# First layer: softplus parts summed by TensorE in PSUM, delta*u on VectorE, and the sequences of ScalarE and TensorE rewritten

### What does this kernel compute?

```python
def _mamba(xn, W_in, conv_w, conv_b, W_xproj, W_dt, b_dt, A_log, D, W_out):
    xz = xn @ W_in.T
    xin, z = jnp.split(xz, 2, axis=-1)
    xc = <depthwise convolution of xin over 4 positions> + conv_b
    u = jax.nn.silu(jnp.swapaxes(xc, 1, 2))
    dt, Bm, Cm = jnp.split(u @ W_xproj.T, [dt_rank, dt_rank + d_state], axis=-1)
    delta = jax.nn.softplus(dt @ W_dt.T + b_dt)
    A = -jnp.exp(A_log)

    def step(h, xs):
        d_t, B_t, C_t, u_t = xs
        dA = jnp.exp(d_t[..., None] * A)
        h = dA * h + (d_t * u_t)[..., None] * B_t[:, None, :]
        y = jnp.einsum('bdn,bn->bd', h, C_t)
        return (h, y)
    ...
    y = jnp.swapaxes(ys, 0, 1) + u * D
    y = y * jax.nn.silu(z)
    return y @ W_out.T

# layer 0, with a layer norm inside
x = x + _L0_conv_ref(_gn(x), ...)
# layer 1: three 1x1 layers to 16 features, then at each of 128 depths four 1x1 layers of 17, 32, 32 and 16 inputs
x = x + _L1_conv_ref(_gn(x), ...)
```

### What does the change do?

v's positive part is made by ScalarE (Relu, into the tile of delta), beside the logarithm. TensorE adds the two parts with an identity matrix into the PSUM banks of v (`sum_softplus`, four products of 128x128 by 128x512). ScalarE copies the sum to delta's tile (`keep_delta`), and VectorE multiplies the banks by u (`step_u`, after the first even scan of a tile in place of `soften` ahead of it); GpSimd no longer has `step_u`. ScalarE's decays of an even unit are issued two pairs ahead and behind the odd ones. TensorE makes the step size before the replication of B and the sums of units 4 and 5, and other steps change places. Four tiles for the second layer's features take the place of two.

```diff
--- before.py
+++ after.py
@@ -180,7 +180,7 @@
         f1 = [[over(64 + 2 * i + a, 1) for a in range(2)] for i in range(2)]
         f2 = [over(68 + i, 1) for i in range(2)]
         ob = [over(70 + i, 1) for i in range(2)]
-        xs = [[over(84 - 4 * i + j, 1) for j in range(4)] for i in range(2)]
+        xs = [[over(k + j, 1) for j in range(4)] for k in (80, 84, 0, 4)]
 
 
         ps = ctx.enter_context(nc.psum_tensor("ps", [P, 8, L], F32))
@@ -193,7 +193,7 @@
         s_dve1, s_pe1 = sem("s_dve_second_setup"), sem("s_pe_second_setup")
         s_x0 = [sem(f"s_x_first{i}") for i in range(PIECES)]
         s_x = [sem(f"s_x_loaded{i}") for i in range(XR)]
-        s_xs = [[sem(f"s_features_loaded{i}{j}") for j in range(4)] for i in range(2)]
+        s_xs = [[sem(f"s_features_loaded{i}{j}") for j in range(4)] for i in range(4)]
         s_x1 = [sem(f"s_x1_stored{i}") for i in range(XR)]
 
         s_st, s_mv, s_gm, s_dev = sem("s_stats"), sem("s_mean_var"), sem("s_group_mean"), sem("s_dev")
@@ -208,6 +208,7 @@
         s_z, s_sz, s_cv, s_u = sem("s_z"), sem("s_silu_z"), sem("s_conv"), sem("s_u")
         s_xd, s_rows, s_dt = sem("s_c_dt_b_product"), sem("s_rows_copied"), sem("s_dt")
         s_sp, s_del, s_du = sem("s_softplus_steps"), sem("s_delta"), sem("s_delta_u")
+        s_spd = sem("s_softplus_summed")
         s_cd, s_dd, s_ud = sem("s_c_stored"), sem("s_delta_stored"), sem("s_delta_u_stored")
         s_cr = [sem(f"s_c_replicated{i}") for i in range(2)]
         s_dr = [sem(f"s_delta_replicated{i}") for i in range(2)]
@@ -261,7 +262,8 @@
 
         def feature_tile(f, j):
 
-            return xs[f % 2][j], s_xs[f % 2][j], 16 * ((f + 1) // 2)
+            at = f - 1 if f <= GQ else (f - 1) % 2
+            return xs[at][j], s_xs[at][j], 16 if f <= GQ else 16 * ((f - 1) // 2)
 
         def feature_source(f, j):
 
@@ -352,12 +354,18 @@
                     k = feature_source(f, j)
                     place, stored = ring(k)
                     sp.wait_ge(s_x1[place], stored)
+                    if f in (3, 4):
+
+                        sp.wait_ge(s_p, 2 * PAIRS * NT)
+                        sp.wait_ge(s_po, PAIRS * NT)
                     if f < 3:
 
                         sp.wait_ge(s_dA, PAIRS * (NT - 1) + 2 * f)
                         sp.wait_ge(s_dAo, 4 * (PAIRS * (NT - 1) + 2 * f))
 
-                    since(sp, s_f1, 2 * (f - 3) + j // 2 + 1 if f > 2 else 0)
+                    if f > GQ:
+                        before = f - 4 if f < GQ + 3 else f - 2
+                        sp.wait_ge(s_f1, 2 * (before - 1) + j // 2 + 1)
                     tile, loaded, _ = feature_tile(f, j)
                     sp.dma_start(tile, out[:, k * L:(k + 1) * L]).then_inc(loaded, 16)
 
@@ -367,8 +375,11 @@
                 if real(i + 1):
                     store_wide(i + 1, delta, delta_d, s_del, s_dd, s_dr)
                     store_wide(i + 1, du, du_d, s_du, s_ud, s_ur)
+                    if i == -1:
+                        replicate_delta(0, 0)
                     replicate_du(i + 1, 0)
-                    replicate_delta(i + 1, 0)
+                    if i >= 0:
+                        replicate_delta(i + 1, 0)
                 if i == -1:
                     replicate_c(0, 0)
                     replicate_odd_b(0, 0)
@@ -390,14 +401,14 @@
                     store_rows_of(i + 2, B_ROW, b_d, s_bd, s_bo)
                     store_rows_of(i + 2, 0, c_d, s_cd, s_cr)
                 if i == NT - 1:
-                    for f in range(1, 3):
+                    for f in range(1, GQ + 1):
                         load_features(f)
 
             for n in range(XR - 1):
                 load_x(n)
             for i in range(-2, NT + 1):
                 layer0(i)
-            for f in range(3, GQ * SETS + 1):
+            for f in range(GQ + 1, GQ * SETS + 1):
                 load_features(f)
 
             for par in range(2):
@@ -443,6 +454,7 @@
                     pe.wait_ge(s_nb, 2)
 
                 since(pe, s_del, n)
+                since(pe, s_du, n)
                 mm(wk[:, 0, :], cen[:, :], xr[place], start=True, stop=True).then_inc(s_cen, 1)
 
             def variance(n):
@@ -470,7 +482,7 @@
                 pe.wait_ge(s_u, 2 * n + h)
                 if h == 0:
 
-                    since(pe, s_p, 2 * (PAIRS * (n - 2) + 3) if real(n - 2) else 0)
+                    since(pe, s_p, 2 * (PAIRS * (n - 2) + 3) if real(n - 2) else 2 * n)
                 mm(z_ps[h], w_z[:, h * P:(h + 1) * P], xnf[n % 2][:, TAPS - 1:], start=True, stop=True).then_inc(s_z, 1)
 
             def c_dt_b(n):
@@ -486,12 +498,19 @@
                     m = mm(wk[:, h, :], w_dt[:, h, :], rows[n % 2], start=True, stop=True)
                 m.then_inc(s_dt, 1)
 
+            def sum_softplus(n):
+                pe.wait_ge(s_sp, 4 * n + 4)
+                for h in range(2):
+                    mm(wk[:, h, :], idn[:, :], delta[:, h, :], start=True, stop=False)
+                    m = mm(wk[:, h, :], idn[:, :], soft[:, h, :], start=False, stop=True)
+                m.then_inc(s_spd, 1)
+
             def replicate_b(n, p):
                 pe.wait_ge(s_rows, n + 1)
 
                 since(pe, s_p, 2 * (PAIRS * n + p))
                 if p == 0 and n == 0:
-                    pe.wait_ge(s_sz, 2 * n + 3)
+                    pe.wait_ge(s_sz, 1)
                 if p == 3 and real(n + 2):
                     pe.wait_ge(s_sz, 2 * (n + 2) + 1)
                 _, g = unit(2 * p)
@@ -521,6 +540,7 @@
                     pe.wait_ge(s_xn, n + 4)
                 elif real(n + 2):
                     pe.wait_ge(s_del, n + 3)
+                    pe.wait_ge(s_du, n + 3)
                 else:
                     pe.wait_ge(s_res, n)
                 for h in range(2):
@@ -529,29 +549,34 @@
                 mm(wk[:, 0, :], idn[:, :], xr[ring(n)[0]], start=False, stop=True).then_inc(s_o, 1)
 
             def layer0(i):
+                if real(i + 1):
+                    sum_softplus(i + 1)
+                if i == -1:
+
+                    pe.wait_ge(s_dve1, 5)
+                    replicate_b(0, 0)
                 if real(i):
                     replicate_b(i, 1)
                 if real(i - 1):
                     add_states(i - 1, 6)
+                    add_states(i - 1, 7)
                 if real(i + 2):
                     center_it(i + 2)
-                if real(i - 1):
-                    add_states(i - 1, 7)
                 if real(i + 2):
                     variance(i + 2)
                 if i == -2:
                     prepare_second()
 
                 if real(i):
+                    replicate_b(i, 2)
                     open_sums(i, 0)
-                    replicate_b(i, 2)
                 if real(i - 1):
                     project_out(i - 1)
+                if real(i + 2):
+                    conv(i + 2, 1)
                 if real(i):
                     add_states(i, 0)
                     add_states(i, 1)
-                if real(i + 2):
-                    conv(i + 2, 1)
 
                 if real(i + 2):
                     conv(i + 2, 0)
@@ -566,20 +591,17 @@
                 if real(i):
                     replicate_b(i, 3)
 
+                if real(i + 2):
+                    c_dt_b(i + 2)
                 if real(i):
                     open_sums(i, 1)
                 if real(i + 2):
-                    c_dt_b(i + 2)
-                if i == -1:
-
-                    pe.wait_ge(s_dve1, 5)
-                if real(i + 1):
+                    step_size(i + 2)
+                if i >= 0 and real(i + 1):
                     replicate_b(i + 1, 0)
                 if real(i):
                     add_states(i, 4)
                     add_states(i, 5)
-                if real(i + 2):
-                    step_size(i + 2)
 
             def first_layer(f, pair):
                 for j in (2 * pair, 2 * pair + 1):
@@ -767,10 +789,17 @@
 
                 since(act, s_ud, 16 * n)
                 A(soft, wk, ACT.Abs).then_inc(s_sp, 1)
-                act.wait_ge(s_sp, 3 * n + 1)
+
+                since(act, s_dd, 16 * n)
+                A(delta, wk, ACT.Relu).then_inc(s_sp, 1)
+                act.wait_ge(s_sp, 4 * n + 1)
                 A(soft, soft, ACT.Exp, scale=-1.0).then_inc(s_sp, 1)
-                act.wait_ge(s_sp, 3 * n + 2)
+                act.wait_ge(s_sp, 4 * n + 3)
                 A(soft, soft, ACT.Ln, bias=onec[:, :]).then_inc(s_sp, 1)
+
+            def keep_delta(n):
+                act.wait_ge(s_spd, n + 1)
+                A(delta, wk, ACT.Copy).then_inc(s_del, 1)
 
             def skip(n, half):
                 act.wait_ge(s_open, 2 * n + half + 1)
@@ -804,37 +833,43 @@
 
             def layer0(i):
                 for p in range(PAIRS):
-                    if real(i) and p < PAIRS - 1:
-                        decay(i, p + 1)
-                    if real(i + 1) and p == PAIRS - 1:
-                        decay(i + 1, 0)
```

(65 more changed lines are left out.)

### Where does the old version spend its time?

How to read it: one execution, slowest core, us unless ns; L and a number is a source line. 1 busy time by engine, 2 the same in 40 slices (tenths; PEclk the granted TensorE clock), 3 DMA queues, 4 the chain that set the end, 5 groups by cost and what they waited for, 6 DMA issues and landing times. The chain is left out here.

```text
span 2275.6 us, 29479 instructions; the slowest of 8 cores (2249.6 to 2275.6 us)
## 1 busy us (share of the span) xinstructions
PE 1660.5 (73%) x10396; PEld 456.0 (20%) x10396; DVE 1949.9 (86%) x1650; ACT 1518.0 (67%) x2255; POOL 1684.3 (74%) x462
## 2 busy tenths in 40 slices
PE   2766777766767667776767766677755699999998
PEld 1212222222212122222212222222211111211111
DVE  4299999999999999999999999999999477676663
ACT  1466666666666666666666666666664299998886
POOL 2199999999999999999999999999999100000000
PEclk9878888888788888888888888788876799998887
DMA  6555665555655656665556655566653311000001
GB/s 197 141 126 135 149 145 140 136 131 144 145 147 140 158 131 146 144 145 139 130 137 153 147 139 149 141 144 148 142 131 84 103 28 21 11 12 11 11 11 15
DMA packets 146946, 261.95 MB, mean 115 GB/s; under 512 B 21648, under 2 KB 22512, under 8 KB 146800
## 3 DMA queue, kind: packets, MB, share of 16 engines
q1 hardware_dynamic: 142080, 253.84, 45.9%
q0 software_dynamic: 3280, 5.24, 1.6%
q10 hardware_dynamic: 1440, 0.99, 0.2%
HBM read 211.75 MB, written 48.23 MB: 114 GB/s over the span
## 5 line engine op out<-in xcount | busy, mean ns | idle before, releaser
L925 POOL TENSOR_TENSOR arena<-arena 128x2048 f32<-128x2048 f32 x255 | 1060.6, 4174 | 14.6 <-DVE arena L1082 14.6
L1091 DVE TENSOR_TENSOR_SCAN arena<-ps,carried,arena 128x512 f32<-128x512 f32 x512 | 612.2, 1256 | 4.0 <-ACT ps L799 4.0
L1082 DVE TENSOR_TENSOR_SCAN arena<-arena,carried,ps 128x512 f32<-128x512 f32 x512 | 612.1, 1256 | 1.3 <-ACT arena L790 1.3
L799 ACT ACTIVATE ps<-arena,a_neg 128x512 f32<-128x512 f32 x512 | 347.8, 689 | 363.7 <-DVE arena L1082 362.0
L937 POOL TENSOR_TENSOR arena<-arena 128x2048 f32<-128x2048 f32 x128 | 534.3, 4174 | 19.4 <-DMA arena<-b_d 19.4
L514 PE MATMUL ps<-arena,sel 128*32 128x512 f32 x2048 | 307.6, 687 | 188.6 <-POOL arena L925 184.0
L1179 DVE SCALAR_TENSOR_TENSOR arena<-arena,neg_p 128x2048 f32<-128x2048 f32 x128 | 299.2, 2350 | 113.7 <-PE ps L640 113.6
L960 POOL DMA_DIRECT2D out<-arena x16 | 13.9, 870 | 485.4 <-ACT arena L881 485.4
L790 ACT ACTIVATE arena<-arena,a_neg 128x512 f32<-128x512 f32 x512 | 326.2, 708 | 1.9 <-DMA arena<-delta_d 1.5
L1062 DVE TENSOR_TENSOR ps<-ps,arena 128x1024 f32<-128x1024 f32 x256 | 300.1, 1216 | 24.8 <-PE ps L498 24.8
L870 ACT ACTIVATE arena<-ps,b2t 128x1024 f32<-128x1024 f32 x256 | 273.3, 1130 | 42.5 <-PE ps L640 42.4
(11 more groups left out here) (137 smaller groups left out, 1451.3 us busy)
## 6 DMA issues: line engine op xcount, KB each, us to landing
arena<-du_d SPq DMA_DIRECT2D x256, 256.0 KB, 5.0
arena<-delta_d SPq DMA_DIRECT2D x256, 256.0 KB, 6.3
arena<-c_d SPq DMA_DIRECT2D x256, 128.0 KB, 4.5
delta_d<-arena SPq DMA_DIRECT2D x32, 512.0 KB, 4.4
du_d<-arena SPq DMA_DIRECT2D x32, 512.0 KB, 5.0
arena<-b_d SPq DMA_DIRECT2D x256, 64.0 KB, 4.5
arena<-in_x SPq DMA_DIRECT2D x16, 512.0 KB, 23.3
xr<-in_x SPq DMA_DIRECT2D x32, 256.0 KB, 2.7
```

The lines of the kernel that those rows point to most:

```text
L799: A(four[:, e, :], drep[:, 4 * half + e, :], ACT.Exp, scale=a_neg[:, 4 * half + e, g:g + 1]).then_inc(s_dAo, 1)
L925: nc.gpsimd.tensor_tensor(hc[at % CR], H[at % HR], c, ALU.mult).then_inc(s_ch, 1)
L1082: V.tensor_tensor_scan(H[2 * at % HR][:, e, :], dA[at % DR][:, e, :], four[:, e, :], carried[:, m, e:e + 1], ALU.mult, ALU.add).then_inc(s ...
L1091: V.tensor_tensor_scan(H[(2 * at + 1) % HR][:, e, :], four[:, e, :], dBu[at % BR][:, e, :], carried[:, m, e:e + 1], ALU.mult, ALU.add).the ...
```

### How long did it take before?

| | |
|---|---|
| time, median of 3 runs | 2258.69 us (2258.18 to 2300.89) |
| profiled execution, its own time | 2277.48 us |
| span of the profiled core (slowest of 8) | 2275.6 us; the others 2249.6 to 2269.0 us |
| VectorE busy | 1949.9 us (86%) |
| GpSimd busy | 1684.3 us (74%), nearly all in the first layer |
| TensorE busy | 1660.5 us (73%) |
| ScalarE busy | 1518.0 us (67%) |

### Did it help?

Faster: a run takes 1.8% less time than it did.

The changed kernel takes 2220.18 us (median) against 2258.43 us before. The ratio, like all ratios here from executions in which no die was slowed, is 0.9824, with a 95% interval of 0.981 to 0.9839: 38 us or 1.8% less.

The account below looks back on a forecast made before the run. GpSimd and VectorE were taken as both full before, VectorE as the bound after, at 50.7 us a tile with wait. 31 tiles x 1.2 us = 37 us plus 4 us at the seam: 2258.7 - 41 = 2218 us, range 2199 to 2246 us.

Parts of the forecast that it names:

- Two full engines, and both had to be relieved: First layer, per tile: GpSimd's 51.9 us falls to 49.6 us, VectorE's 51.9 us to 50.2 us if its wait goes.
- The tile: First layer: a tile falls to 50.7 us, 1.2 us less, over 31 tiles 37 us.
- the wait left over before delta\*u: VectorE in each first-layer tile: about 0.5 us of wait left on average after the change.
- TensorE's sum and ScalarE's copy: Chain behind Ln in each tile: 4.5 to 7.5 us, with scan 0 covering 4.8 us after times_b.
- The start: First tiles: no term in the sum; ScalarE's and TensorE's added work was set against their idle time per tile.
- The seam: Passage from first to second layer: some 4 us saved, as the second layer no longer waits for its features.
- The way to the other side: First layer: TensorE's sum starts late, delta*u waits 3 us or more; tile 52.2 us, kernel about 2264 us.

### Why was the prediction right in its sum, and where its terms were off?

The prediction gave 2218 us with a range of 2199 to 2246 us; measured were 2220.2 us. The main step held, and three terms were mis-sized in ways that cancelled. That the sum came within 2 us is luck: 48 us were won in the run over the tiles where 37 were forecast and 5.5 us at the seam where 4 were, 9 us were lost at the start where nothing was, and the slowest core, which is the metric, moved 4 us further from the median core.

**Two full engines, and both had to be relieved: right.** The prediction read that GpSimd's row of 12 x 4.13 + 2.32 = 51.9 us filled a tile, that VectorE's 50.2 us had one wait of about 1.7 us in it, and that the change takes away both. This is the main cause of the measured gain: GpSimd's delta\*u product, 2.32 us in each of 32 tiles, left the engine that was full. With that product alone put back on GpSimd, and everything else of the change kept, the kernel took 2269.1 us instead of 2220.2, and its run over the tiles 1648 us instead of 1596, against 1644 us before. The other half alone, the step size made early in the kernel before, gave 2249.9 us, 10 us less than the kernel before; GpSimd was then busy for 1500.00 of 1500 us. A wait on VectorE that could be taken away cost almost nothing while GpSimd set the pace. The Trainium skill, in Perfetto Trace Analysis under GPSIMD Engine Instruction, says to time GpSimd by the spacing of starts and not by the reported span. The trace agrees: rows of 4.17 to 4.20 us start 4.13 us apart. Summing the reported spans of 4.17 and 2.37 us would give 52.4 us a tile, the spacings give 51.9 us, and with the step size alone made early, when GpSimd never stood still, a tile took 51.8 us.

**The tile: 1.2 us expected, 1.7 us measured in the middle of the run.** The prediction had a tile fall from 51.9 to 50.7 us. From 300 to 1700 us it fell from 52.2 to 50.5 us (spacing of one VectorE operation, medians of the cores); over the whole run with its first and last tiles it is 48 us, or 1.5 us a tile, where the sum had 37 us. Two sizes were off. Before, a tile took 0.3 us more than GpSimd's row: with the step size alone made early it took 51.8 us. After, the wait left over before delta\*u, 0.5 us by the prediction, was 7.0 us in 25 tiles, 0.3 us each. TensorE's sum and ScalarE's copy took from 1034.8 to 1041.5 us in the tile looked at, 6.6 us by the rows, inside the 4.5 to 7.5 us that were forecast, but Ln, which comes ahead of them, ended 1.4 us before `times_b` (VectorE's product with B) did, where 1 us was forecast. The tile without a wait took 50.18 us, against 50.2 forecast.

**The start: not in the sum, 9 us lost.** The prediction counted ScalarE's two passes, TensorE's four products and the copy only where idle time covers them. In the first two tiles little covers them: at most the first scans run, and VectorE waits for delta. Going by the median of the cores, VectorE's second group of even scans came 81.1 us after TensorE's first product, 72.0 us before the change. Here is VectorE's timeline of one core (core 4) over the first two tiles of the changed kernel:

```profile
85.79 1.23 DVE L1073 TENSOR_TENSOR arena<-ps,arena 128x1024 f32<-128x1024 f32 x1 [18.14 <-ACT arena L802]
...
118.72 4.81 DVE L1115 TENSOR_TENSOR_SCAN arena<-ps,carried,arena 128x512 f32<-128x512 f32 x4 [9.26 <-ACT ps L828]
124.55 1.23 DVE L1073 TENSOR_TENSOR arena<-ps,arena 128x1024 f32<-128x1024 f32 x1 [1.02 <-ACT arena L802]
...
131.54 0.75 DVE L1068 SCALAR_TENSOR_TENSOR xnf<-ps,cs,arena 128x512 f32<-128x512 f32 x1 [3.50 <-ACT arena L748]
```

VectorE waits for ScalarE's copy of the first delta (L802), then for odd decays that stand behind tile 1's softplus on ScalarE (L828), for tile 1's copy, and last for the norm of tile 2 (L748), since TensorE may centre that tile only when delta\*u has been read out of the same PSUM banks. That it is the chain and not the new order of the first iterations was shown in two steps: with that order put back alone the start took 83.0 us, and with the softplus of before in the first two tiles as well it took 72.7 us. The kernel's time did not fall with it (2220.9 us), because four cores of that run took 1602 to 1612 us over the tiles; the others took 1595 to 1598 us. The median core did gain, 2203.4 us instead of 2208.8 us. Why the four cores are slower is open.

**The seam (from VectorE's last odd scans to its first copied product of the second layer): 4 us expected, 5.5 us measured, and mostly for another reason.** The prediction put it down to features that are loaded in time. TensorE's wait for such a load, 0.5 to 3.9 us on every core before, did go (median 1.7 us). But with two feature tiles put back in place of four, the seam grew by only 1.4 us. Of the rest, the last projection is one part. Its six product instructions took 4.9 us in a row at a granted clock of 0.57 (mostly 1.2 GHz) on the slowest core before, with a first part of 3.78 us there and on three more of the eight cores, and 1.98 us on the other four; on the slowest core after they took 2.8 us at 1.00 (2.4 GHz), with a first part of 1.98 us on all eight. Ahead of it, summing the last states, TensorE worked 5.3 us in one row on that core after, and on the slowest core before in three rows of 1.9 us with 5.07, 2.19 and 0.21 us of idle time ahead of them. The Trainium skill, in TensorE: Matmul & The Clock Gate under What's actually happening, says that the clock is throttled by default and that activity releases it; the trace agrees in direction. That the new grouping of the sums is what raised the clock is read from these rows and was not tried by itself.

**The way to the other side: right in kind.** It was said that the sum could start late, so that delta\*u waits 3 us or more. The kernel as changed avoids this, but by the placing of one product group alone: with the step size moved behind the sums of units 4 and 5 again, VectorE waited 7.75 us for the copy in the tile looked at and the kernel took 2438.2 us, 7 us more in each tile.

### What carries over to other kernels?

When two engines are both within 4% of full, work out each one's row per tile and take the larger: a wait on the second is worth only the difference, as here 10 us of the 53 us that VectorE's wait alone would suggest, until the first is relieved. When work is moved from a full engine to a chain through idle ones, count it twice: in the steady tile, where other work may hide it, and in the first tiles, where nothing does. After such a move, read how long the consumer would still wait if one step slipped; here one group of products, moved behind the replication of B and two groups of sums in TensorE's order, cost 218 us.

### What did the runs show of the hardware?

TensorE's sum of four products of 128x128 by 128x512 (eight instructions) took from 3.7 to 5.7 us in the middle of the run, by the clock that it found. Its timeline in one tile of the changed kernel (core 7):

```profile
1034.84 2.08 PE L504 MATMUL ps<-arena,idn 128*128 128x512 f32 x2 [1.45 <-ACT arena L798]
1036.71 1.92 PE L505 MATMUL ps<-arena,idn 128*128 128x512 f32 x2
1038.41 1.15 PE L504 MATMUL ps<-arena,idn 128*128 128x512 f32 x2
1039.40 1.02 PE L505 MATMUL ps<-arena,idn 128*128 128x512 f32 x2
```

The granted clock was 0.50 from 1034.8 to 1038.6 us and 1.00 from 1038.7 to 1041 us, so the first half ran at 1.2 GHz and the second at 2.4 GHz, and TensorE had been idle for 1.45 us ahead of it. On core 4 the same four rows took 1.12, 1.02, 1.02 and 1.02 us. The share of the two levels decides whether VectorE waits: of the 25 tiles of core 7 from 400 to 1650 us, ten had a sum of 3.7 us and no wait before delta\*u, and fifteen a sum of 5.4 to 5.6 us and a wait of 0.4 to 0.6 us.
